# Messages mixed per edge before they are summed, and VectorE's centring and one-hot rows built per tile

### What does this kernel compute?

```python
h = max(layernorm(x), 0)                      # s: 64 scalars, v: 32 x 3 vectors
xs_e, xv_e = (s @ W1_s)[src], (v . W1_v)[src]
w = silu(edge_embed @ fc_w1 + fc_b1) @ fc_w2 + fc_b2
m0_a = w_ss * xs_e * sh0                      # 64
m1_a = (w_sv * xs_e)[:, :, None] * sh1        # 64 x 3
m1_b = w_vs[:, :, None] * xv_e * sh0          # 32 x 3
m0_b = w_vv * einsum('emc,ec->em', xv_e, sh1) # 32
agg = segment_sum(concat(m0_a, m0_b, m1_a, m1_b), dst)
out_s = agg_s @ W2_s + s @ Wsc_s
out_v = einsum('nmc,mk->nkc', agg_v, W2_v) + v . Wsc_v
```

### What does the change do?

A message now has 256 features per edge: the product w_sv * xs_e stands in it once. TensorE transposes them (transposes_msg), ScalarE copies the transposed features (copy_msgT), TensorE multiplies them by the output weights per edge (mixed), and ScalarE copies the 224 (first layer) or 192 (second) resulting columns per tile (copy_z). VectorE multiplies the 32 columns common to the three components by the harmonics and adds them (add_common). Then TensorE sums the mixed rows with the one-hot matrix as the stationary operand (sums). The spread and the copy of the sums are gone. In the first layer self_connection is the last part of the former outputs. Separately, the centring of edge rows and the one-hot matrix are built tile by tile with one scalar per partition.

```diff
+class Message:
+    def __init__(self, first):
+        self.outw = SW if first else MUL0
+        self.cols = self.outw + MUL1 + VEC
+        if first:
...
+            self.spans = [(0, self.outw + MUL1), (self.outw, self.cols)]
+        else:
...
+            self.spans = [(0, MUL1 + self.outw), (MUL1, self.cols)]
...
             def edge_h(t):
-                dve.tensor_tensor(he[:, t.half, :, 0:b, :], xg[:, t.slot, 0:b, :].rearrange(parts, c=PARTS_X), mean,
-                                  ALU.subtract).then_inc(he_ready, 1)
+                for j in range(b):
+                    ins = dve.tensor_scalar(he[:, t.half, :, j, :], in_parts(xg[:, t.slot, j, :]), mv[:, t.half, 0, j, 0:1], None, ALU.subtract)
+                ins.then_inc(he_ready, 1)
             def one_hot(t):
-                    ins = dve.tensor_tensor(sel[:, t.half, 0:b, :], iota_n[:, 0:b, :], rel[:, t.n, 0:b].unsqueeze(2).to_broadcast([P, b, NT]),
-                                            ALU.is_equal)
+                    for j in range(b):
+                        ins = dve.tensor_scalar(sel[:, t.half, j, :], iota_n[:, 0, :], rel[:, t.n, j:j + 1], None, ALU.is_equal)
             def products(t):
-                if first:
-                    dve.wait_ge(pw_ready, t.n + 1)
-                    dve.tensor_tensor(msg[:, t.half, 0:b, 1:4, 0:MUL0], pw[:, 0:b, :].unsqueeze(2).to_broadcast([P, b, 3, MUL0]),
-                                      e1.to_broadcast([P, b, 3, MUL0]), ALU.mult)
+            def add_common(t):
+                dve.wait_ge(z_copied, t.n + 1)
+                dve.tensor_tensor(zv[:, 0:b, :, :], z[:, :, lay.common:lay.common + MUL1].unsqueeze(2).to_broadcast([P, b, 3, MUL1]),
+                                  harmonics(t)[:, :, 1:4].unsqueeze(3).to_broadcast([P, b, 3, MUL1]), ALU.mult).then_inc(zv_ready, 1)
+                dve.wait_ge(zv_ready, t.n + 1)
+                dve.tensor_tensor(vectors, vectors, zv[:, 0:b, :, :], ALU.add).then_inc(z_ready, 1)
             def step(T):   # VectorE
                 if t := T(3):
                     messages(t)
+                if t := T(4):
                     one_hot(t)
                 if (t := T(0)) and first:
                     edge_h(t)
+                if t := T(4):
+                    add_common(t)
...
-            def spread(t, j):
-            def copy_agg(t):
+            def copy_msgT(t):
+                act.wait_ge(msgT_done, t.n + 1)
+                hold(act, z_done, t.freed(2))
+                act.copy(msgT[:, t.half, 0:b, :], msgT_ps[t.half].rearrange("p (j f) -> p j f", j=PAIR)[:, 0:b, :]).then_inc(msgT_copied, 1)
+            def copy_z(t):
+                act.wait_ge(z_done, t.n + 1)
+                hold(act, sums_done, t.freed(2))
+                act.copy(z_sb[:, t.half, 0:b, 0:lay.cols], z_ps[t.half][:, 0:b, :]).then_inc(z_copied, 1)
             def step(T):   # ScalarE
                 if t := T(4):
-                    copy_agg(t)
+                    copy_msgT(t)
...
+                if (t := T(4)) and first:
+                    copy_z(t)
                 if t := T(2):
                     copy_xw(t)
+                if (t := T(4)) and not first:
+                    copy_z(t)
...
+            def transposes_msg(t):
+                pe.wait_ge(msg_ready, t.n + 1)
+                hold(pe, msgT_copied, t.freed(deep))
...
+                        ins = pe.transpose(msgT_ps[t.half][:, at:at + P], msg[:, t.half, j, k * P:(k + 1) * P], ident[:, :])
+            def mixed(t):
+                pe.wait_ge(msgT_copied, t.n + 1)
+                hold(pe, z_copied, t.freed(deep))
...
+                        ins = pe.matmul(z_ps[t.half][:, j, c0:c1], msgT[:, t.half, j, k * P:(k + 1) * P], w[f"out{k}_"][:, :],
+                                        start=fresh, stop=True, skip_group_check=not fresh)
+            def sums(t):
+                pe.wait_ge(z_ready, t.n + 1)
+                pe.wait_ge(sel_ready, t.n + 1)
...
+                    ins = pe.matmul(to, sel[:, t.half, j, :], z, start=fresh, stop=not t.serial, skip_group_check=not fresh)
             def step(T):   # TensorE
                 if t := T(4):
-                    sums(t, [0] if first else [0, 1])
+                    transposes_msg(t)
                 if (t := T(2)) and first:
                     radial(t)
-                if (t := T(4)) and first:
-                    sums(t, [1])
                 if t := T(5):
-                    outputs(t)
+                    sums(t)
+                    if first:
+                        self_connection(t)
                 if (t := T(PRE)) and first:
                     pre(t)
+                if (t := T(4)) and first:
+                    mixed(t)
                 if t := T(2):
                     edges(t)
+                if (t := T(4)) and not first:
+                    mixed(t)
...
```

More of the change, by code:

```diff
@@ L38 @@
 SW = MUL0 + MUL1
-BLOCKS = 4 * SW // P
+FEAT = 2 * MUL0 + MUL1 + VEC
+BLOCKS = FEAT // P
 WN = 2 * MUL0 + 2 * MUL1
@@ L115, in run_steps @@
     return n_long
[L118 to L122, removed]
+class Message:
[3 more added lines that the diff above has]
+        if first:
+            self.ss, self.vv, self.sv, self.vs = 0, MUL0, SW, SW + MUL0
+            self.scalar, self.common, self.vector = 0, self.outw, self.outw + MUL1
+            self.spans = [(0, self.outw + MUL1), (self.outw, self.cols)]
+        else:
+            self.sv, self.ss, self.vv, self.vs = 0, MUL0, 2 * MUL0, 2 * MUL0 + MUL1
+            self.common, self.scalar, self.vector = 0, MUL1, MUL1 + self.outw
+            self.spans = [(0, MUL1 + self.outw), (MUL1, self.cols)]
 def hold(eng, sem, count):
@@ L231, in build @@
         sel = sb("sel", [P, 2, PAIR, NT])
-        aggT = sb("aggT", [P, 2, PAIR, BLOCKS, NT])
+        msgT = sb("msgT", [P, 2, PAIR, FEAT])
+        z_sb = [sb(f"z_sb{k}", [P, 2, PAIR, 2 * P if k == 0 else Message(False).cols]) for k in range(2)]
+        zv = sb("zv", [P, PAIR, 3, MUL1])
         fe = sb("fe", [P, 2, PAIR, 2 * SW])
@@ L237, in build @@
         front_ps = ps("front_ps", [P, 2 * PAIR, 512])
-        agg_ps = ps("agg_ps", [P, PAIR, 512])
+        mid_ps = ps("mid_ps", [P, PAIR, 512])
         out_ps = ps("out_ps", [P, PAIR, 512])
@@ L477, in _ @@
             pe.wait_ge(s_to_pe, 1)
-            pe.matmul(agg_ps[:, 0, 0:1], ones[:, :], bad[:, :], start=True, stop=True).then_inc(s_from_pe, 1)
+            pe.matmul(mid_ps[:, 0, 0:1], ones[:, :], bad[:, :], start=True, stop=True).then_inc(s_from_pe, 1)
 class SecondFeatures:
@@ L768, in one_layer @@
     st, mv, ve, rs, nmr, he, hn, she = v["st"], v["mv"], v["ve"], v["rs"], v["nmr"], v["he"], v["hn"], v["she"]
-    hT, hid, xw_sb, pw, qv, tv, msg = v["hT"], v["hid"], v["xw_sb"], v["pw"], v["qv"], v["tv"], v["msg"]
-    base, base_i, sel, aggT, fe = v["base"], v["base_i"], v["sel"], v["aggT"], v["fe"]
+    hT, hid, xw_sb, qv, tv, msg = v["hT"], v["hid"], v["xw_sb"], v["qv"], v["tv"], v["msg"]
+    base, base_i, sel, msgT, zv, fe = v["base"], v["base_i"], v["sel"], v["msgT"], v["zv"], v["fe"]
+    z_sb, lay = v["z_sb"][layer], Message(first)
     st2, mv2, ve2, rs2, nmr2, h2, hT2 = (v[k] for k in ("st2", "mv2", "ve2", "rs2", "nmr2", "h2", "hT2"))
-    front_ps, agg_ps, out_ps = v["front_ps"], v["agg_ps"], v["out_ps"]
+    front_ps, mid_ps, out_ps = v["front_ps"], v["mid_ps"], v["out_ps"]
     hT_ps, xw_ps = front_ps[:, 0:PAIR, :], front_ps[:, PAIR:2 * PAIR, :]
@@ L789, in one_layer @@
         w_ps = xw_ps[:, 0, 0:PAIR * WN].rearrange("p (j c) -> p j c", j=PAIR)
-    sums_ps = [agg_ps, agg_ps if first else hT_ps]
+    msgT_ps = [mid_ps[:, 0, :], mid_ps[:, 0, :] if first else hT_ps[:, 0, :]]
+    z_ps = [bank[:, 0:PAIR * lay.cols].rearrange("p (j c) -> p j c", j=PAIR)
+            for bank in (mid_ps[:, 1, :], mid_ps[:, 1, :] if first else hT_ps[:, 1, :])]
     lin_ps = w_ps
@@ L802, in one_layer @@
     long_tiles = v["long_tiles"]
-    outw = SW if first else MUL0
+    outw = lay.outw
     def sem(name):
@@ L853, in one_layer @@
     msg_ready = sem("msg_ready")
-    spread_ready = None if first else sem("spread_ready")
+    msgT_done = sem("msgT_done")
+    msgT_copied = sem("msgT_copied")
+    z_done = sem("z_done")
+    z_copied = sem("z_copied")
+    zv_ready = sem("zv_ready")
+    z_ready = sem("z_ready")
+    sums_done = sem("sums_done")
+    sums_closed = None if first else sem("sums_closed")
     base_set = sem("base_set")
@@ L858, in one_layer @@
     sel_ready = sem("sel_ready")
[L859 to L862, removed]
+    out_done = sem_first("out_done")
     gates_ready = sem_first("gates_ready")
@@ L865, in one_layer @@
     rows_ready = sem("rows_ready")
+    rows_read = gated_ready if first else rows_ready
     base_added = None if first else sem("base_added")
@@ L953, in load_waits @@
                     sp.wait_ge(sel_ready, t.n)
-                    sp.wait_ge(she_ready if first else spread_ready, t.n)
+                    sp.wait_ge(zv_ready, t.n)
```

(125 more changed lines are left out.)

16 lines of the change are left out of this document (4 added, 12 removed).

### What did one profiled run look like?

How to read it: one execution, slowest core, us unless ns; L and a number is a source line. 1 busy time by engine, 2 the same in 40 slices (tenths; PEclk the granted TensorE clock), 3 DMA queues, 4 the chain that set the end, 5 groups by cost and what they waited for, 6 DMA issues and landing times. The chain is left out here.

```text
span 2339.1 us, 79209 instructions
## 1 busy us (share of the span) xinstructions
PE 2162.9 (92%) x22003; PEld 2039.8 (87%) x22004; DVE 1909.4 (82%) x8636; ACT 1924.4 (82%) x5167; POOL 1710.8 (73%) x2130
## 2 busy tenths in 40 slices
PE   0889998989999999999999999949999999999997
PEld 0788988889989999889999999839999999999996
DVE  6877898879889899988888888727888888777785
ACT  2677888778888889878989989728899999888885
POOL 4866787668878878777777777418888888777772
PEclk9998999999999999999999999959999999999998
DMA  5465556745444454444444445217777777777773
GB/s 159 88 153 144 140 134 189 192 115 134 128 128 126 128 130 132 120 124 133 128 133 133 131 127 136 92 52 198 203 204 201 202 204 202 197 191 192 192 191 101
DMA packets 459460, 351.31 MB, mean 150 GB/s; under 512 B 188108, under 2 KB 431550, under 8 KB 459022
## 3 DMA queue, kind: packets, MB, share of 16 engines
q1 hardware_dynamic: 345247, 142.42, 24.3%
q0 software_dynamic: 57872, 136.60, 23.5%
q10 hardware_dynamic: 55904, 67.22, 8.3%
HBM read 199.00 MB, written 151.77 MB: 150 GB/s over the span
## 5 line engine op out<-in xcount | busy, mean ns | idle before, releaser
L1628 PE MATMUL out_ps<-w_out,aggT 128*128 128x128 f32 (+1 forms) x4932 | 602.5, 272 | 19.9 <-issue 13.7
L1628 PEld LDWEIGHTS out_ps<-w_out,aggT 128*128 128x128 f32 x4932 | 589.0, 193 | 23.9 <-issue 18.5
L1063 POOL DMA_INDIRECT xg<-in_x,win x411 | 479.5, 1167 | 141.9 <-issue 120.9
L1063 POOL DMA_INDIRECT xg<-table,from_row x411 | 423.7, 1031 | 189.0 <-issue 131.8
L1613 PE MATMUL agg_ps<-sel,msg 128*128 128x128 f32 x3708 | 522.4, 282 | 14.9 <-DVE msg L1239 9.2
L1613 PEld LDWEIGHTS agg_ps<-sel,msg 128*128 128x128 f32 x3708 | 461.5, 194 | 20.0 <-DVE msg L1239 10.6
L1444 ACT ACTIVATE msg<-pw,win 128x64 f32<-128x64 f32 x1233 | 343.7, 358 | 3.9 <-DVE pw L1220 3.9
L1455 ACT COPY aggT<-agg_ps 128x768 f32<-128x768 f32 (+1 forms) x310 | 247.9, 800 | 77.7 <-PE agg_ps L1613 35.6
L1085 POOL TENSOR_SCALAR ve<-mv 128x2 f32<-128x2 f32 x206 | 73.7, 358 | 227.0 <-DVE mv L1280 200.3
L1410 ACT ACTIVATE hn<-xn,nmr,rs 128x192 f32<-128x192 f32 x411 | 201.4, 541 | 43.1 <-DVE nmr L1171 42.4
L1076 POOL TENSOR_TENSOR rs<-ve,neghalf 128x4 f32<-128x4 f32 x206 | 221.1, 1073 | 17.2
(11 more groups left out here) (195 smaller groups left out, 5192.1 us busy)
## 6 DMA issues: line engine op xcount, KB each, us to landing
base_tab<-kept ACTq DMA_DIRECT2D x205, 320.0 KB
kept<-base_tab POOLq DMA_DIRECT2D x205, 320.0 KB
xn<-in_x SPq DMA_DIRECT2D x411, 80.5 KB, 1.8
table<-kept SPq DMA_DIRECT2D x410, 80.0 KB
out<-kept SPq DMA_DIRECT2D x410, 80.0 KB
ee_sb<-ee_parts SPq DMA_DIRECT2D x411, 22.5 KB, 1.7
ee_parts<-part SPq DMA_DIRECT2D x45, 196.0 KB
ee_sb<-ee_parts SPq DMA_DIRECT2D x411, 18.0 KB
```

The source lines that it names most:

```text
L1063: pool.indirect_dma_start(out=xg[:, t.slot, j, 0:D], out_offset=None, in_=edge_rows, in_offset=bass.IndirectOffsetOnAxis(ap=at, axis=0)).t ...
L1628: ins = pe.matmul(rows[0:NT, j, c0:c1], aggT[:, t.half, j, k, :], w[f"out{k}_"][:, :], start=fresh, stop=True, skip_group_check=not fresh)
```

### How long did it take before?

| what | value |
|---|---|
| median of 3 runs | 2287.73 us (2285.31 to 2295.54) |
| span of the profiled execution | 2339.1 us |
| TensorE busy, matmul / weight load | 2162.9 / 2039.8 us (92% / 87%) |
| VectorE, ScalarE busy | 1909.4, 1924.4 us (82%, 82%) |
| GpSimd busy | 1710.8 us (73%) |
| sums (L1613) and outputs (L1628) on TensorE | 681.7 and 804.3 us |
| aggT copy (L1455) of 768 columns, mean | 800 ns |
| spread (L1444), 1233 ScalarE operations | 343.7 us |
| one-hot (L1195) / centring (L1144), mean | 418 / 551 ns |

### What happened to the run time?

Slower: a run takes 4.2% more time than it did.

| | before | after |
|---|---|---|
| median | 2286.15 us (2285.31 to 2295.54) | 2387.35 us (2376.91 to 2391.45) |
| ratio | | 1.0423, interval 1.0393 to 1.0453 |
| span of the profiled execution | 2339.1 us | 2375.1 us |
| TensorE, VectorE, ScalarE busy | 92%, 82%, 82% | 87%, 90%, 73% |

The change costs about 101 us. The traced execution after is the fastest of five (2376.91 us, 10 us under the median), so the two traces show 86 of the 101 us.

What follows compares the result with a forecast made beforehand. Second layer bound by a ring of waits through TensorE, ScalarE and VectorE (3.85 us a step, about +65 us), first layer by nearly full ScalarE (about 6.65 us, -20 us), forms even: 2330 us, range 2262 to 2375.

Steps and rivals of the forecast that it cites:

- the ring: Second layer: sums wait for add_common, that for copy_z, that for the previous step's mixing; 3.85 us a step, about +65 us.
- an average step of 3.57 us: Second layer: the step of the kernel before against which the forecast 3.85 us was set, over 205 steps.
- VectorE's own order: Second layer: VectorE's 3.1 us of work plus 0.7, nearly the same step length as the 3.85 us.
- this step: First layer: TensorE drops from 6.66 to about 5.9 us, nearly full ScalarE holds about 6.65 us a step; -20 us.
- The gap of 0.46 us ahead of xw_sb: First layer, ScalarE: put down to TensorE, but taken as the base_tab store's issue, so ScalarE is nearly full.
- The saving: First layer: TensorE's work per step was to fall from 6.66 to about 5.9 us.
- The base of 6.65 to 6.85 us: First layer: the present step length, against which the forecast step of about 6.65 us was set.
- Centring and one-hot per tile: VectorE's per-tile forms: taken as even within 0.1 us a step.
- The strongest way to the other side: First layer: 0.46 us gap truly waits for TensorE, VectorE's forms much shorter; 6.3 us a step, 2250 us; faster overall 0.24.

Runs made afterwards that it cites:

- the program of before: Kernel before with centring and one-hot per tile alone, TensorE's program unchanged: 2293.4 us, ratio 1.0003; its traced execution spans 2289.3 us.
- the message path alone: Changed kernel with centring and one-hot put back to one VectorE operation per pair of tiles: 2390.35 us, ratio to before 1.0405.

### Why the prediction had the direction right and the size wrong

The forecast was slower at 2330 us, in a range of 2262 to 2375. The measured median is 2387.35, against 2286.15 before: 57 us above the forecast and 12 above the range.

**The main cause: the message is mixed before it is summed, and that puts ScalarE's copy of the mixed rows (copy_z) and VectorE's add_common between two groups of TensorE work, so that the step becomes a ring, a closed chain of waits through three engines.** In the second layer the sums wait for add_common, that for copy_z, that for mixing, and mixing stands behind the sums and edges of its own step. The ring is 3.81 us long; the step before was 3.50, with TensorE busy throughout. With 205 steps that is 64 us, and between two traces the second layer grew by 64.7 us (3.0 of them in its last serial pass). With mixing and its copy moved ahead of the edges the step was 3.70 us and the kernel took 2364.22 us. With 0.31 us taken out of VectorE's work beside the ring the step stayed at 3.81 us and VectorE waited 0.31 us longer. So TensorE's saved passes (its busy share fell to 85% there) could not be used. The first layer grew by 22 us between the traces. The other 15 of the 101 us lie outside these two traces: the traced execution after ran 10 us under its median, and that with the program of before ran 5 us above the median of before.

**The second layer: the mechanism was forecast, and the size came out by luck, by errors that cancel.** The prediction summed the ring to 3.85 us and gave +65 us; it is 3.81 us and 64.7. But it set this against an average step of 3.57 us, taken from the trace of before, whose span is 53 us above the median; from 3.57 to 3.85 us it would be only 57 us. The steady 3.50 us of its own timeline was the right base. It also put VectorE's own order at nearly the same length, 3.8; that is 3.70 us.

**The first layer: this step failed.** The prediction had TensorE drop from 6.66 to 5.9 us a step and ScalarE, nearly full with the store's issue, hold the step at 6.65 us, a gain of 20 us. It lost 22 us between the traces, which is 42 of the 57 us that the forecast missed. Three things were wrong.

- What sets the step of the changed kernel is a ring of TensorE and ScalarE: radial matmul, sums, self-connection, pre, mixing, edges, transposes of h, then ScalarE's xw_sb, then the next radial matmul. With 8 of the 12 self-connection passes left out the step fell to 6.47 us and the kernel to 2339.52 us; with less VectorE work (centring and one-hot as before) it stayed at 6.71; with the store taken off ScalarE it stayed at 6.72 and ScalarE only waited longer, 0.70 us (that kernel took 2402.5 us, 15 us more, which is not explained). In the kernel before the same ring, with the outputs in place of the mixing, can be read from the trace: the radial matmul starts 0.15 us after the end of xw_sb in both. But TensorE shows no idle time there, and no run tested it. The gap of 0.46 us ahead of xw_sb was covered twice: in the trace with TensorE's program of before, the store's issue and the transposes of h both end at 1430.60 us. Taking away the first showed the second.
- On that ring the change takes 2.10 us and puts in 1.90, plus longer handovers: 4.78 became 4.85 us. The rest of what it removes lay in the shadow of ScalarE's copy. A count of TensorE's work over the whole step missed this. The saving was put too high too: 2.93 us (sums 0.83 and 0.72, outputs 1.38) made way for 2.50 (transposes 0.60, sums 0.82, mixing 1.08), 0.43 and not about 0.75 us less.
- The base of 6.65 to 6.85 us came from the same trace of before; the steady step is 6.65.

**The step accounts for about 14 of the 22 us of the first layer (0.07 us times 205).** By the starts of the radial matmuls, the changed kernel took 11.9 us more than the program of before for the first 100 turns (729.4 against 717.5), 7.5 more for the next 104 (708.2 against 700.7), and 2.6 more for the last serial pass. So some 5 us of the first 100 turns do not come from the steady step. Three traces with the same program for the first layer (the changed kernel, the one with mixing ahead of the edges, the one with less VectorE work in the second layer) took 729.4, 737.1 and 733.5 us for these turns, so 5 us is no more than this part varies by. The stretch from 330 to 530 us in the windows view, with the program of before (first fence) and after (columns: TensorE matmul and weight load, VectorE, ScalarE and GpSimd busy with their instructions, granted clock of TensorE, DMA share, GB/s):

```profile
330.00:530.00 200.00, 187.24 (x2080) 173.82 (x2078) 179.00 (x898) 170.96 (x390) 149.26 (x199) 0.97 0.64 168
```

```profile
330.00:530.00 200.00, 175.86 (x1709) 149.43 (x1707) 170.02 (x848) 160.81 (x385) 127.59 (x180) 0.92 0.59 158
```

ScalarE has 14 operations a step before and 15 after, so this stretch made 27.9 and 25.7 steps: 2.2 steps, or 15 us, fewer. The first 100 turns lose less than that in all, since the changed kernel was 2 us ahead after 40 of them, at about 350 us. The granted clock is lower there, 0.92 against 0.97, in the part of the first layer where the DMA traffic is highest. From 130 to 530 us VectorE waits as long for the node rows to land in both (20.3 and 20.4 us), while TensorE's waits for xw_sb ahead of the radial matmul grow from 6.0 to 19.5 us. Whether the clock, these waits or the data are the cause was not tried, and it stays open.

**Centring and one-hot per tile: right.** They were forecast as even. The kernel before with them alone took 2293.4 us beside 2295.2 us without (1.0003), and the changed kernel without them 2390.35 us. They lengthen VectorE's work, and VectorE had waits to take it in.

The strongest way to the other side, 2250 us by a first layer of 6.3 us a step, did not come: even with the ring shortened the step stopped at 6.47 us, where neither ScalarE nor VectorE had a wait left to give.

The Trainium skill (Perfetto Trace Analysis, "Identifying the Most-Contended Engine") advises to take the engine with the highest occupancy as the one to optimize first. After the change that is VectorE in the second layer, at 95%, and 0.31 us less work on it a step left the step at 3.81 us: here the measurement decides for the ring.

### What carries over to other kernels?

Before counting the work that a change takes off a busy engine, write down the ring that sets the step (which operation waits for which, through all engines, until it closes), and count only what lies on it; an operation in the shadow of another engine's copy gives nothing back. Where a change puts another engine's steps between two groups of one engine's work, the order within that engine is part of the price: moving one group ahead of another gave 23 us here. A gap can be covered by two causes at once, and the trace names one; take the base of a step from a steady stretch, and check the profiled span against the median first.

### What did the runs show of the hardware that was not expected?

A VectorE operation with one tensor and one scalar per partition was not shorter than one with two tensors of the same size: centring 192 columns took 402 ns in that form, and two-tensor operations of 192 columns took about 350.

GpSimd's small copy of the node attributes got faster when centring changed its form; it runs beside centring (in the trace of before it starts 0.17 us after centring does). The groups of GpSimd, first with the message path alone (centring reads two tensors), then with the forms alone (one tensor and a scalar):

```profile
L1092 POOL COPY a_sb<-xn 128x2 f32<-128x2 f32 x205 | 81.3, 397 | 0.5 <-DVE mv L1153 0.4
```

```profile
L1073 POOL COPY a_sb<-xn 128x2 f32<-128x2 f32 x205 | 38.8, 189 | 0.0
```

It is 397 and 189 ns; in the kernels before and after it is 385 and 182, so it follows the form and not the message path. One-hot changed its form in the same runs; that centring is the one rests on the two running at the same time. The Trainium skill (SBUF — State Buffer, "Who interferes with whom") says that a VectorE instruction with two SBUF inputs contends with a GpSimd instruction that reads SBUF, and one with a single input outside the two-port modes does not; these four groups agree with it. It did not move the time.
